# The last turn of the dense layers ends in two halves of two tiles

**Trace summary.** The page is one execution under the profiler, slowest core; times in us unless marked ns, Lnnn a source line. Parts: engine busy times, 40 slices in busy tenths (PEclk is TensorE's granted clock), DMA queues, the critical chain, the costliest instruction groups (busy, mean ns, idle before and its releaser), DMA issues.

```text
span 1368.6 us, 24933 instructions
## 1 busy us (share of the span) xinstructions
PE 1320.5 (96%) x7554; PEld 827.6 (60%) x7554; DVE 753.4 (55%) x1444; ACT 753.8 (55%) x1021; POOL 190.9 (14%) x364
## 2 busy tenths in 40 slices
PE   6999999999999999998699999999999999999996
PEld 4665333333333333333488888888888888888885
DVE  6995373646556453325753854737547375473733
ACT  4677999999999999996221222212222122221311
POOL 4665031212122221301000000000000000000000
PEclk9998999999999999999799999999999999999998
DMA  5689644544444433321110100100001000010000
GB/s 181 238 248 267 183 128 117 133 136 117 124 132 115 134 82 93 89 54 47 39 31 0 37 11 0 46 0 31 15 0 46 0 31 15 0 46 0 16 0 18
DMA packets 65881, 102.75 MB, mean 75 GB/s; under 512 B 13088, under 2 KB 27296, under 8 KB 64416
## 3 DMA queue, kind: packets, MB, share of 16 engines
q1 hardware_dynamic: 64752, 100.75, 25.6%
q10 hardware_dynamic: 1072, 1.31, 0.3%
HBM read 68.45 MB, written 33.55 MB: 75 GB/s over the span
## 4 chain that ended last, share of the span: by engine, by line
PE 50%; DVE 0%; issue 0%; DVEq 0%; ACT 0%
PE psum L1412 48%; PE psum L1121 2%; PE psum L1131 0%; DVE y L1588 0%; DVE st L1156 0%; DVE y L1168 0%; DVE ob L1519 0%; DVEq L1326 0%; DVE mv_ffn L1159 0%; ACT sd L1461 0%; DVE rs L1166 0%; DVE mv_ffn L1161 0%; DVEq L88 0%; DVEq L1327 0%; DVEq L1531 0%
## 5 line engine op out<-in xcount | busy, mean ns | idle before, releaser
L965 ACT ACTIVATE probs<-psum 128x1024 f32<-128x1024 f32 (+1 forms) x576 | 505.8, 1028 | 7.7 <-PE psum L993 5.5
L1012 PE MATMUL psum<-probs,V 128*32 128x512 f32 (+3 forms) x2560 | 326.3, 541 | 0.0
L993 PEld LDWEIGHTS psum<-QT,KT 64*128 64x128 f32 x1280 | 112.8, 185 | 239.5 <-ACT probs L965 224.1
L1486 ACT ACTIVATE temp<-psum,S_scales 128x512 f32<-128x512 f32 x128 | 86.7, 689 | 293.4 <-PE psum L1412 292.9
L1412 PE MATMUL psum<-ha_s,Wr 128*128 128x512 f32 x1024 | 240.7, 396 | 0.0
L1412 PE MATMUL psum<-hb_s,Wr 128*128 128x512 f32 x1024 | 240.2, 395 | 0.0
L993 PE MATMUL psum<-QT,KT 64*128 64x512 f32 (+3 forms) x1280 | 228.3, 423 | 3.4 <-ACT probs L965 1.9
L1412 PEld LDWEIGHTS psum<-ha_s,Wr 128*128 128x128 f32 x1024 | 192.9, 188 | 45.0
L1412 PEld LDWEIGHTS psum<-hb_s,Wr 128*128 128x128 f32 x1024 | 192.1, 188 | 45.0
L940 POOL TENSOR_SCALAR_AFFINE_SELECT probs<-probs 128x256 f32<-128x256 f32 (+1 forms) x288 | 111.9, 408 | 401.7 <-ACT probs L965 394.6
L1056 DVE COPY o_sb<-psum 128x512 f32<-128x512 f32 x32 | 22.0, 688 | 243.6 <-PE psum L1012 243.6
(11 more groups left out here) (86 smaller groups left out, 901.7 us busy)
## 6 DMA issues: line engine op xcount, KB each, us to landing
KT<-qk_parts SPq DMA_DIRECT2D x256, 64.0 KB, 2.3
QT<-qk_parts SPq DMA_DIRECT2D x256, 64.0 KB, 2.3
staged<-wffn SPq DMA_DIRECT2D x11, 1024.0 KB, 5.2
v_all<-vst SPq DMA_DIRECT2D x8, 1024.0 KB, 5.9
qk_parts<-hi SPq DMA_DIRECT2D x16, 512.0 KB, 5.4
qk_parts<-lo SPq DMA_DIRECT2D x16, 512.0 KB, 7.0
V<-v_all SPq DMA_DIRECT2D x32, 256.0 KB, 3.2
X<-x SPq DMA_DIRECT2D x8, 512.0 KB, 7.6
```

What stands on the lines that cost most here:

```text
L965: nc.scalar.activation(probs[i % NPB][:, 0:n], p_s[i % NSB][:, 0:n], ACT.Exp).then_inc(probs_ready, 1)
L993: ins = pe.matmul(p_s[i % NSB][:, n * QW + c:n * QW + c + w], KT[rows, h // 2, kb * P:(kb + 1) * P], QT[rows, h // 2, qt * QW + q0:qt * QW ...
L1012: ins = pe.matmul(p_o[order % 2][h * STRIP:(h + 1) * STRIP, q0:q0 + w], V[:, kb, h, :], probs[i % NPB][:, n * QW + c:n * QW + c + w], star ...
L1486: nc.scalar.activation(dst, bank[n % NBK][:], ACT.Gelu, scale=S[:, layer, m:m + 1]).then_inc(h23_ready, 1)
```

**Starting point.**

| what | value |
|---|---|
| median of 3 runs | 1371.43 us (1370.66 to 1372.6) |
| the profiled execution's own time | 1370.28 us |
| its span | 1368.6 us |
| TensorE (PE) busy | 1320.5 us, 96% |
| VectorE (DVE) busy | 753.4 us, 55% |
| ScalarE (ACT) busy | 753.8 us, 55% |
| mean granted TensorE clock | 0.986 |

**Computes.**

```python
def _L0_attn_ref(x, Wq, Wk, Wv, Wo, q_norm_w, k_norm_w):
    q, k, v = ...
    q = apply_rope(rmsnorm(q, q_norm_w), cos, sin)
    k = apply_rope(rmsnorm(k, k_norm_w), cos, sin)
    attn = jnp.einsum('bhqd,bhkd->bhqk', q, k) * scale
    attn = attn + causal[None, None, :, :]
    attn = jax.nn.softmax(attn, axis=-1)
    out = jnp.einsum('bhqk,bhkd->bhqd', attn, v)
    ...
    return out @ Wo

def _tlin(x, w, s):
    return jnp.einsum('bsi,oi->bso', x, w) * s

def _L0_ffn_ref(x, ...):
    h = jax.nn.silu(_tlin(x, w1_w, w1_s)) * _tlin(x, w2_w, w2_s)
    h = jax.nn.gelu(_tlin(h, h1_w, h1_s), approximate=False)
    h = jax.nn.gelu(_tlin(h, h2_w, h2_s), approximate=False)
    return _tlin(h, w3_w, w3_s)

x = x + _layernorm(_L0_attn_ref(_layernorm(x), ...))
x = x + _layernorm(_L0_ffn_ref(_layernorm(x), ...))
```

**Patch.** In the last turn, TensorE takes tiles 0 and 1 together, then tile 2 alone, then tile 3 alone, instead of all four together. VectorE scales tiles 0 and 1 and then does their statistics, norm and addition before it scales tiles 2 and 3 and does theirs. ScalarE takes two square roots over two tiles each instead of one over four, and SyncE issues two stores of two tiles each. The other seven turns keep their order. The matmuls are the same in number and shape.

```diff
--- before.py
+++ after.py
@@ -1150,21 +1150,22 @@
     nc.vector.tensor_tensor(lo, bank_tokens(bank), hi.bitcast(F32), ALU.subtract).then_inc(ready, 1)
 
 
-def ln_stats(nc, g, step, n, tile, var_ready):
-
-    for j in range(TG):
+def ln_stats(nc, g, step, n, tile, var_ready, j0=0, j1=TG):
+
+    for j in range(j0, j1):
         step.add(nc.vector.bn_stats(g.st[:, n, j], tile(j)))
     step.join()
-    for j in range(TG):
+    for j in range(j0, j1):
         step.add(nc.vector.bn_aggr(g.mv[:, n, j], g.st[:, n, j]))
     step.join()
-    nc.vector.tensor_scalar(g.mv[:, n, :, 1], g.mv[:, n, :, 1], LN_EPS, None, ALU.add).then_inc(var_ready, 1)
-
-
-def ln_apply(nc, g, step, n, tile, out):
-
-    step(nc.vector.reciprocal(g.rs[:, n], g.sd[:, n]))
-    for j in range(TG):
+    nc.vector.tensor_scalar(g.mv[:, n, j0:j1, 1], g.mv[:, n, j0:j1, 1], LN_EPS, None,
+                            ALU.add).then_inc(var_ready, 1)
+
+
+def ln_apply(nc, g, step, n, tile, out, j0=0, j1=TG):
+
+    step(nc.vector.reciprocal(g.rs[:, n, j0:j1], g.sd[:, n, j0:j1]))
+    for j in range(j0, j1):
         step.add(nc.vector.tensor_scalar(out(j), tile(j), g.mv[:, n, j, 0:1], g.rs[:, n, j:j + 1],
                                          ALU.subtract, ALU.mult))
 
@@ -1359,9 +1360,11 @@
                     load_at(sp, g, attn_t, 1, at_in)
                     load_x(sp, g, x, 1, x_in)
                     peeled(sp, NG, body)
-                    sp.wait_ge(ob_ready, NG)
-                    store(NG - 1)
-                    sp.wait_ge(out_done, (NG + 1) * 16)
+                    for b in range(2):
+                        pair = slice(2 * b, 2 * b + 2)
+                        sp.wait_ge(ob_ready, NG + b)
+                        sp.dma_start(ov[NG - 1, :, pair], ob[:, pair]).then_inc(out_done, 16)
+                    sp.wait_ge(out_done, (NG + 2) * 16)
                     sp.wait_ge(at_in, NG * 16)
                     sp.wait_ge(x_in, NG * 16)
                 by_inputs(sp, program, unbounded.sync, again.load, again.wait_loads_used)
@@ -1444,8 +1447,11 @@
                             pe.wait_ge(h23_ready, at(it, 2 * HC, 4 * HC))
                         toks = [slice(j * P, (j + 1) * P) for j in range(TG)]
                         if exact:
-                            use(D, *[[(ha_s[:, p, c, toks[j]], W3[:, c, :], 2 * (2 * HC + c) + p if j == 0 else None)
-                                      for p, c in order] for j in range(TG)])
+                            ends = [[(ha_s[:, p, c, toks[j]], W3[:, c, :], 2 * (2 * HC + c) + p if j == 0 else None)
+                                     for p, c in order] for j in range(TG)]
+
+                            for together in (ends[:2], ends[2:3], ends[3:]) if last else (ends,):
+                                use(D, *together)
                         else:
                             for tok in toks:
                                 use(D, [(ha[:, c, tok], W3[:, c, :], None) for c in range(HC)])
@@ -1486,7 +1492,10 @@
                                 nc.scalar.activation(dst, bank[n % NBK][:], ACT.Gelu,
                                                      scale=S[:, layer, m:m + 1]).then_inc(h23_ready, 1)
                     peeled(act, NG, body)
-                    tail(NG - 1)
+                    for b in range(2):
+                        pair = slice(2 * b, 2 * b + 2)
+                        act.wait_ge(var_f, NG + b)
+                        nc.scalar.activation(g.sd[:, 2, pair], g.mv[:, 2, pair, 1], ACT.Sqrt).then_inc(std_f, 1)
                 by_inputs(act, program, unbounded.scalar, again.scalar)
 
             @block.vector
@@ -1518,6 +1527,18 @@
                     dve.wait_ge(out_done, at(turn, 16, 16))
                     nc.vector.tensor_tensor(ob[:], y[:], x2[:, turn % 2], ALU.add).then_inc(ob_ready, 1)
                     wait_apart(dve, passed, ob_ready, turn + 1)
+
+                def end_pair(step, b):
+
+                    j0, j1 = 2 * b, 2 * b + 2
+                    wait_apart(dve, passed, y_ready, at(NG - 1, TG, TG + j1))
+                    ln_stats(nc, g, step, 2, y_tile, var_f, j0, j1)
+                    dve.wait_ge(std_f, NG + b)
+                    ln_apply(nc, g, step, 2, y_tile, y_tile, j0, j1)
+                    step.join()
+                    dve.wait_ge(out_done, NG * 16)
+                    nc.vector.tensor_tensor(ob[:, j0:j1], y[:, j0:j1], x2[:, (NG - 1) % 2, j0:j1],
+                                            ALU.add).then_inc(ob_ready, 1)
 
                 def tail_start(turn):
                     step = Chain(dve, passed, step_f, at(turn, LN_STEPS, 0))
@@ -1582,12 +1603,19 @@
                                     else:
                                         nc.vector.tensor_copy(by_token(xfT[:], b),
                                                               bank_tokens(p_mix[b][:])).then_inc(xs_ready, 2)
-                        for j in range(TG):
+                        def put_y(j):
                             n = 4 * HC + j
                             dve.wait_ge(pe_ready, at(it, USES, n + 1))
                             nc.vector.tensor_tensor(y[:, j], bank[n % NBK][:, 0:D], S3[:], ALU.mult).then_inc(y_ready, 1)
+
+                        if last:
+                            step = Chain(dve, passed, step_f, at(it, LN_STEPS, 0))
+                        for b in range(2):
+                            for j in (2 * b, 2 * b + 1):
+                                put_y(j)
+                            if last:
+                                end_pair(step, b)
                     peeled(dve, NG, body)
-                    tail_end(NG - 1, tail_start(NG - 1))
                 by_inputs(dve, program, unbounded.vector, again.vector)
 
 
```

**Forecast.** The prediction took a serial tail as the bound: VectorE's chain and one store behind the last output matmul. Gains of 1.7 us (chain) and 0.8 us (store), together 2.5 us, gave 1368.9 us, range 1367.5 to 1370.7 in 8 of 10 cases.

**After the run.** The kernel needs nearly the same time, 0.22% less.

| what | before | with the change |
|---|---|---|
| median of 20 runs each | 1371.55 us (1369.47 to 1374.33) | 1368.78 us (1365.11 to 1370.35) |
| ratio to before | | 0.9978, 95% interval 0.9971 to 0.9985 |
| profiled execution: own time | 1370.28 us | 1367.77 us |
| its span | 1368.6 us | 1366.0 us |
| TensorE, VectorE, ScalarE busy | 1320.5, 753.4, 753.8 us | 1320.5, 753.9, 753.9 us |

The change is faster. The ratio is worth 0.22% or 3.0 us of 1371.5 (interval 2.1 to 4.0 us). The interval holds the bound of 0.2%, so the runs say "faster" surely and "by over 0.2%" only as the likelier of two.

The account below looks back on a forecast made before the run.

Parts of the forecast that it names:

- TensorE gains no stall from the new order: Last output matmuls: the hidden layer's last split ends at 1349.30, before TensorE needs it (1350.66); TensorE still ends at 1355.07.
- A half of the chain costs 4.45 us: VectorE's tail: two tiles cost 0.75 + 0.75 + 0.74 + 0.62 plus nearly the whole fixed part, 1.6: 4.45 us.
- VectorE, not TensorE, sets the end of the second half: Tail: the second half is ready before VectorE is free, and VectorE runs it from 1355.4 to 1359.85 us.
- The chain gives 1.7 us: VectorE's scaling to addition in the last turn: it ends at 1359.85 instead of 1361.56, a gain of 1.7 us.
- The half-sized last store gives 0.8 us, and the rest of the 7 us behind the chain is fixed: Behind the last addition: DMA engines are busy 1.6 us of 7.00; half the bytes save about 0.8, the rest stays.
- The first half's store is long done by then: Tail: the store of tiles 0 and 1 is long finished when the last store, carrying two tiles, comes.
- The way to the other side: Tail: halved steps shrink less, extra instructions come late, two chains exceed 9.5 us, the store gives nothing: about 1372 us.
- The chances: Whole kernel's time: faster by over 0.2% with 0.43, within 0.2% with 0.51, slower by over 0.2% with 0.06.

**Why the prediction was right, and which term was off.**

The forecast was 1368.9 us, 2.5 us under the kernel before. Measured were 1368.78 us, and by the ratio 3.0 us less than before (2.1 to 4.0). The main cause of the gain is the overlap of half the last turn's VectorE chain with TensorE's last matmuls. Counted from the start of the 64 output matmuls, the last addition ended at 14.33 us before and at 12.73 us with the change. It takes both parts of the change. With TensorE's order put back to four tiles together and all else kept, it ended at 16.04 us, and the kernel took 1372.4 us against 1370.96 before. With TensorE's new order alone it ended at 13.96 us, and the kernel took 1369.97 us, not to be told from 1370.96.

| what the kernel did in the tail | last addition ends | from there to the span's end | time against before |
|---|---|---|---|
| before | 14.33 us | 7.04 us | |
| the change | 12.73 us | 5.95 us | -3.0 us (-4.0 to -2.1) |
| the change with one store | 12.72 us | 6.30 us | -1.9 us (-3.4 to -0.4) |
| only addition and store in two | 14.31 us | 6.31 us | -0.1 us (-1.5 to +1.2) |
| the change, four tiles together | 16.04 us | 5.95 us | +1.1 us (-0.1 to +2.3) |
| only TensorE's new order | 13.96 us | 6.85 us | -0.8 us (-2.1 to +0.3) |
| the change, tiles 2 and 3 together | 12.76 us | 5.78 us | -3.8 us (-5.3 to -2.3) |
| the change, first half without statistics and norm | 11.98 us | 5.69 us | -4.5 us (-6.0 to -2.9) |

(The differences in time are the ratio and its interval times 1371 us.)

Step by step:

- *TensorE gains no stall from the new order.* It held. Counted from the start of the 64 output matmuls, the last split of the hidden layer ended at 2.07 us and the first half's scaling began at 3.76 us (forecast 3.72). The 64 matmuls took 7.75 us with the new order and 7.84 before; two kernels with the old order also took 7.75 and one with a new order 7.84, so the order does not set it.
- *A half of the chain costs 4.45 us, since the fixed part is paid in each.* It held. The first half took 1351.08 to 1355.61, 4.53 us, and the second 1355.53 to 1360.05, 4.52 us, with 0.08 us of overlap; together 8.97 us, where all four tiles had taken 7.17 us in one chain. Within it one size was off: the addition of two tiles was put at 0.62 us, half of 1.23, and took 0.69. The Trainium skill, "VectorE: DVE Perf Modes", section "The TRN2 errata — SBUF-src ops pay a fixed extra latency per instruction", gives (N + 151) / 0.96 ns for an fp32 addition of N values in a partition; an estimate from it is 0.69 us for 512 and 1.22 us for 1024. The traces agree with both (0.69, and 1.22 to 1.23).
- *VectorE, not TensorE, sets the end of the second half.* It held. With tiles 2 and 3 ended together the last addition came at 12.76 us, as with the change at 12.73. With the first half's statistics and norm left out, the wait for TensorE came back (1.34 us) and the addition ended 0.75 us sooner.
- *The chain gives 1.7 us.* It gave 1.60, of which up to 0.08 is the shorter matmul time. What is missing is the addition that was put 0.07 us too small in the second half, and a start of the first half 0.04 us later than forecast.
- *The half-sized last store gives 0.8 us, and the rest of the 7 us behind the chain is fixed.* The mechanism fits the traces and the size is uncertain. The DMA engines' busy time at the end fell from 0.23 x 7.00 = 1.6 to 0.13 x 7.00 = 0.9 us, 0.7 us less. The rest is not fixed: without that busy time the stretch was 5.4 us before, 4.7 us in the change with its store put back into one, and 5.0 us with the change. So single pairs of profiles say little: 7.04 against 5.95 us gives 1.09, 6.30 against 5.95 gives 0.35. All seven profiles with either one store of 512 KB or a last store of 256 KB alone give more: the stretch was 7.04, 6.85 and 6.30 us with 512 KB, and 5.95, 5.95, 5.78 and 5.69 us with 256 KB. The two groups do not touch, and their means are 0.9 us apart. (The eighth kernel, with two stores of 256 KB issued 0.6 us apart at the end, has 6.31 us.) By time the store's part is 3.0 - 1.9 = 1.1 us, with an uncertainty larger than itself. The Trainium skill, "DMA: Bandwidth & Descriptors", section "Specifications", puts the HBM limit for a core at about 358 GB/s; an estimate from that page is 0.73 us for 256 KB. The traces agree within their grain: the 0.7 us above, and 246 to 372 GB/s in the five slices of 0.16 us in which the last store's data moved.
- *The first half's store is long done by then.* Only just: it was issued at 1355.64 and took 4.1 us to land, so to 1359.7, some 0.3 us before the second was issued. It cost nothing that the trace shows.
- *The way to the other side: two chains over 9.5 us and a store that gives nothing.* Neither came: the chains took 8.97 us, and the stretch behind them fell in every kernel with the small last store.
- *The chances.* A gain of less than 0.2% was held slightly likelier (0.51) than a larger one (0.43). The central value measured, 0.22%, lies just over that bound, and the interval (0.15 to 0.29%) on both sides of it. The sum of 1.7 and 0.8 us was 0.2 us under what the pair of profiles shows from the matmuls' start on (21.37 - 18.68 = 2.69 us). That the forecast of 1368.9 us came within 0.1 us of the median is in part luck, as the medians of the unchanged kernel differ by 0.6 us from one set of runs to another (1370.96, 1371.46 and 1371.55 us).

What stays open is the exact size of the store's share: about 0.9 us by the groups of profiles, 0.35 to 1.35 us by single pairs of them. Runs that scatter by some microseconds do not settle it.

**What to carry to other kernels.**

A serial tail behind the last matmul is shortened only if the producer ends part of its results early and the consumer takes that part through its whole chain at once: either alone gave little or lost. Price each part as the halved work plus the whole of the fixed steps (here 4.5 us for half of a 7.2 us chain), and see whether the first part fits under the producer's remaining work; if it does not, the second part starts late, and here ended 0.75 us later than it did when the first part was cut short. Where the gain is smaller than the scatter of the runs, read the tail from an event ahead of the change, not from the start of the span.

**What the runs showed of the hardware.**

- The 64 output matmuls of the last turn, ahead of everything that the change shortens, started between 1346.49 and 1348.53 us in eight profiled executions of eight kernels, while the tail behind them repeated within some hundredths: the last addition came at 12.72, 12.73 and 12.76 us in the three kernels where it should be the same. So 2.0 us of scatter lies ahead of the tail in these eight. The runs without a kept trace (1369.47 to 1374.33 us before) are not split up in this way.
- The last store's time from issue to landing varied more than VectorE's chain. With 512 KB it was 4.0, 3.7 and 3.3 us in three kernels, with 256 KB (no other store in flight) 2.9, 2.7, 2.7 and 2.4 us in four. From the landing to the end of the span it was then 3.0 us before (1361.59 + 4.0 = 1365.6, span 1368.6), and 3.0 to 3.3 us in all eight kernels: none of the cuts of the store touched this part.
- A single profile of each side had shown 1.09 us for the halved store, and another pair 0.35. Most of the difference is the landing of the 512 KB store, 4.0 us in one and 3.3 us in the other.
